# Attention over graph edges: VectorE's steps regrouped, GpSimd's product held until a named step, two engine orders swapped

**Profiler page.** The page is one execution under the profiler, slowest core; times in us unless marked ns, Lnnn a source line. Parts: engine busy times, 40 slices in busy tenths (PEclk is TensorE's granted clock), DMA queues, the critical chain, the costliest instruction groups (busy, mean ns, idle before and its releaser), DMA issues. The chain is left out here.

```text
span 5219.6 us, 102507 instructions
## 1 busy us (share of the span) xinstructions
PE 3377.8 (65%) x17643; PEld 2297.6 (44%) x17644; DVE 3805.1 (73%) x11391; ACT 1168.9 (22%) x2421; POOL 3396.2 (65%) x2907
## 2 busy tenths in 40 slices
PE   5322222221477777556888788788877888777868
PEld 2111111111366666543555455455545555555547
DVE  7686555556688888786877777777777777777764
ACT  3100000001322222523222222222222222222221
POOL 3677777777334334004888888888777888878870
PEclk9655555555688888768999999999999999999989
DMA  6566666664466666437888888888888888888875
GB/s 186 174 192 193 194 194 193 193 191 127 100 150 152 149 150 142 140 98 207 183 178 181 178 179 180 180 178 181 179 177 177 182 177 178 180 176 182 179 148 155
DMA packets 714037, 891.76 MB, mean 171 GB/s; under 512 B 112381, under 2 KB 544481, under 8 KB 713726
## 3 DMA queue, kind: packets, MB, share of 16 engines
q0 software_dynamic: 217200, 396.10, 37.7%
q1 hardware_dynamic: 439758, 392.80, 26.5%
q10 hardware_dynamic: 56976, 101.87, 6.5%
HBM read 652.30 MB, written 238.06 MB: 171 GB/s over the span
## 5 line engine op out<-in xcount | busy, mean ns | idle before, releaser
L1623 POOL DMA_INDIRECT sums<-msg_bsum,k_sidx x831 | 1322.9, 1592 | 287.5 <-issue 236.4
L1760 PEld LDWEIGHTS msg_both_ps<-msg_onehot,msg_hid 128*128 128x128 f32 x3712 | 552.3, 206 | 1219.1 <-DVE msg_bsum L1667 694.4
L1637 POOL DMA_INDIRECT msg_ga<-ab,k_bsrc x832 | 828.1, 995 | 348.2 <-issue 202.0
L1773 PE MATMUL msg_pre_ps<-msg_rw,msg_lt 128*128 128x512 f32 x1856 | 1030.9, 639 | 9.0 <-DMA msg_rw<-ab 9.0
L1725 ACT ACTIVATE msg_low_ps<-msg_xs 128x512 f32<-128x512 f32 x928 | 558.0, 601 | 1989.2 <-DVE msg_xs L1694 1981.0
L680 POOL DMA_INDIRECT max_xe<-rows,l_index x832 | 810.4, 974 | 261.1 <-issue 253.1
L1760 PE MATMUL msg_both_ps<-msg_onehot,msg_hid 128*128 128x64 f32 x3712 | 616.9, 292 | 513.6 <-DVE msg_bsum L1667 501.0
L1704 DVE TENSOR_TENSOR msg_hid<-msg_xs,msg_low_ps 128x512 f32<-128x512 f32 x928 | 634.5, 684 | 90.2 <-ACT msg_low_ps L1725 71.2
L1762 PE MATMUL msg_both_ps<-msg_hid,msg_same 128*128 128x256 f32 x1856 | 654.5, 437 | 0.0
L1693 DVE TENSOR_TENSOR msg_xs<-msg_pre_ps,msg_ga 128x256 f32<-128x256 f32 x928 | 388.8, 419 | 363.3 <-issue 170.8
L1023 POOL TENSOR_TENSOR att_px<-l_outside,att_p 128x544 f32<-128x544 f32 x257 | 288.8, 1124 | 466.5 <-PE att_sum_ps L1129 415.8
(11 more groups left out here) (297 smaller groups left out, 4935.9 us busy)
## 6 DMA issues: line engine op xcount, KB each, us to landing
msg_rw<-ab SPq DMA_DIRECT2D x928, 128.0 KB
l_outside<-xe SPq DMA_DIRECT2D x1028, 72.0 KB, 2.7
xe<-max_xe SPq DMA_DIRECT2D x104, 576.0 KB, 3.1
max_src<-srcs ACTq DMA_DIRECT2D x104, 512.0 KB, 4.0
att_keyrow<-key ACTq DMA_DIRECT2D x257, 128.0 KB, 3.5
msg_lt<-in_efT SPq DMA_DIRECT2D x928, 32.0 KB
rows<-node_rows SPq DMA_DIRECT2D x50, 288.0 KB
max_begin<-begin ACTq DMA_DIRECT2D x104, 128.0 KB, 2.6
```

The costliest lines, as they stand in the source:

```text
L1623: pool.indirect_dma_start(T.sums[k % 2], bass.IndirectOffsetOnAxis(ap=K.sidx[:, k:k + 1], axis=0), bsum[:, (k + 1) % SB, :], None, compute ...
L1637: pool.indirect_dma_start(ga[:, (k + 1) % RB, :], None, T.ab, bass.IndirectOffsetOnAxis(ap=K.bsrc[:, k:k + 1], axis=0)).then_inc(s_ga[k % ...
L1760: pe.matmul(fwd_ps[u % 2][:, q * WIN:(q + 1) * WIN], hid[:, b % 2, u, HID + q * P:HID + (q + 1) * P], onehot[:, b, u, :], start=True, stop ...
L1773: pe.matmul(pre_ps[u % 2][:, :], lt[:, b, u, :], rw[:, b % 2, u, :], start=True, stop=True).then_inc(s_pre, 1)
```

**Starting point.**

| what | value |
|---|---|
| median of 3 runs | 5218.32 us |
| the profiled execution's own time | 5221.5 us |
| its span | 5219.6 us |
| first and last of the additions to `acc` (L1065) in the span | 1366.6 and 2094.2 us |
| VectorE busy, 1700 to 1800 us | 86.01 us of 100 |
| TensorE busy, 1700 to 1800 us | 76.52 us of 100 |
| GpSimd busy, 1700 to 1800 us | 39.16 us of 100 |
| ScalarE busy, 1700 to 1800 us | 28.15 us of 100 |
| granted TensorE clock, 1700 to 1800 us | 0.81 |
| GpSimd's product (L1023), 1400 to 2050 us | 229 times, mean 1125 ns |

**Reference program.**

```python
def rel_gat(W, a_s, a_d, b, mask):
    x = (node_inp @ W).reshape(N, H, D)
    es = jnp.einsum('nhd,hd->nh', x, a_s)
    ed = jnp.einsum('nhd,hd->nh', x, a_d)
    logit = jax.nn.leaky_relu(es[src] + ed[dst], NEG_SLOPE)
    ...
    p = jnp.exp(logit - mx[dst]) * mask[:, None]
    den = jax.ops.segment_sum(p, dst, num_segments=N)
    alpha = p / jnp.where(den > 0, den, 1.0)[dst]
    msg = alpha[..., None] * x[src]
    out = jax.ops.segment_sum(msg, dst, num_segments=N)
```

**Change tried.** VectorE's `select` becomes four functions, `terms`, `logits`, `slope` and `less`, and a tick runs in the order: `terms` of group t-3, `less` of group t-4, `logits` of t-3, `spread` of t-1, `slope` of t-3, then the four additions of group t-6 (before: t-7) one after another. The reduced terms `dv` get two buffers, and the common semaphore of these steps becomes three. GpSimd's product of group j also waits until the leaky step of group j+1 is done. ScalarE's tick becomes the exponential of t-4, `keep` of t-3, and the key load of t. TensorE's tick runs `sums` of t-5 ahead of `expand` of t-2.

```diff
--- before.py
+++ after.py
@@ -984,7 +984,7 @@
         xe = flat(K.outside[:, :, :])[:, 0:RG * U * XW].rearrange("p (b u c) -> p b u c", b=RG, u=U)
         keyrow = ph.sb("keyrow", [P, RG, U * P], BF16)
         keyT = ph.sb("keyT", [P, RG, U * P], BF16)
-        dv = ph.sb("dv", [P, U, S2])
+        dv = ph.sb("dv", [P, 2, U, S2])
         keyhot = ph.sb("keyhot", [P, RG, U, P])
         logit = ph.sb("logit", [P, U, H])
         leaky = ph.sb("leaky", [P, U, H])
@@ -996,8 +996,8 @@
         sum_ps = [[ph.ps(f"sum_ps{b}{q}", [P, 2, XR]) for q in range(U // 2)] for b in range(2)]
         s_xe = [ph.sem(f"xe{b}") for b in range(RG)]
         s_kr = [ph.sem(f"kr{b}") for b in range(RG)]
-        s_kh, s_hot, s_kT, s_dst, s_sc, s_arg, s_p, s_px, s_sum, s_acc = (
-            ph.sem(n) for n in ("kh", "hot", "kT", "dst", "sc", "arg", "p", "px", "sum", "acc"))
+        s_kh, s_hot, s_kT, s_dst, s_dv, s_lg, s_lk, s_arg, s_p, s_px, s_sum, s_acc = (
+            ph.sem(n) for n in ("kh", "hot", "kT", "dst", "dv", "lg", "lk", "arg", "p", "px", "sum", "acc"))
         block = ph.block()
         key = T.key.rearrange("(j u) e -> j (u e)", u=U)
 
@@ -1019,6 +1019,7 @@
                 pool.wait_ge(s_p, j + 1)
                 if past(j, 2):
                     pool.wait_ge(s_sum, (j - 1) * U)
+                pool.wait_ge(s_lk, min(j + 2, GROUPS) if isinstance(j, int) else j + 2)
                 settle(pool, K)
                 pool.tensor_tensor(px[:, b % 2, :, :].rearrange("p u (h s) -> p u h s", h=H),
                                    xe[:, b, :, 0:XR].rearrange("p u (h s) -> p u h s", h=H),
@@ -1029,7 +1030,7 @@
         @block.vector
         def _(dve):
 
-            windows = Windows(nc, dve, mybir.EngineType.DVE, K.reg_kw, KWINDOWS - 1, U, 2 * RG, 7)
+            windows = Windows(nc, dve, mybir.EngineType.DVE, K.reg_kw, KWINDOWS - 1, U, 2 * RG, 6)
 
             def spread(j, b):
                 dve.wait_ge(s_kr[b], filled(j, b, RG, 16))
@@ -1037,25 +1038,31 @@
                     dve.wait_ge(s_hot, j - RG + 1)
                 dve.tensor_scalar(keyT[:, b, :], keyrow[:, b, :], K.part1[:, 0:1], None, ALU.is_equal).then_inc(s_kT, 1)
 
-            def select(j, b, step):
-                if step == -1:
-                    dve.wait_ge(s_dst, j + 1)
-                    if past(j, 1):
-                        dve.wait_ge(s_arg, j)
-                    dve.tensor_reduce(dv[:, :, :], dst_ps[b % 2][:, :, :].rearrange("p u (t c) -> p u c t", t=TERMS),
-                                      AX.X, ALU.add).then_inc(s_sc, 1)
-                elif step == 0:
-                    dve.wait_ge(s_xe[b], filled(j, b, RG, 16 * U))
-                    dve.wait_ge(s_sc, j * 3 + 1)
-                    dve.tensor_tensor(logit[:, :, :], xe[:, b, :, XR:XW], dv[:, :, 0:H], ALU.add).then_inc(s_sc, 1)
-                elif step == 1:
-                    dve.wait_ge(s_sc, j * 3 + 2)
-                    dve.scalar_tensor_tensor(leaky[:, :, :], logit[:, :, :], SLOPE0, logit[:, :, :], ALU.mult, ALU.max).then_inc(s_sc, 1)
-                else:
-                    dve.wait_ge(s_sc, j * 3 + 3)
-                    if past(j, RG):
-                        dve.wait_ge(s_p, j - RG + 1)
-                    dve.tensor_tensor(arg[:, b, :, :], leaky[:, :, :], dv[:, :, H:S2], ALU.subtract).then_inc(s_arg, 1)
+            def terms(j, b):
+                dve.wait_ge(s_dst, j + 1)
+                if past(j, 2):
+                    dve.wait_ge(s_arg, j - 1)
+                dve.tensor_reduce(dv[:, b % 2, :, :], dst_ps[b % 2][:, :, :].rearrange("p u (t c) -> p u c t", t=TERMS),
+                                  AX.X, ALU.add).then_inc(s_dv, 1)
+
+            def logits(j, b):
+                dve.wait_ge(s_xe[b], filled(j, b, RG, 16 * U))
+                dve.wait_ge(s_dv, j + 1)
+                if past(j, 1):
+                    dve.wait_ge(s_lk, j)
+                dve.tensor_tensor(logit[:, :, :], xe[:, b, :, XR:XW], dv[:, b % 2, :, 0:H], ALU.add).then_inc(s_lg, 1)
+
+            def slope(j, b):
+                dve.wait_ge(s_lg, j + 1)
+                if past(j, 1):
+                    dve.wait_ge(s_arg, j)
+                dve.scalar_tensor_tensor(leaky[:, :, :], logit[:, :, :], SLOPE0, logit[:, :, :], ALU.mult, ALU.max).then_inc(s_lk, 1)
+
+            def less(j, b):
+                dve.wait_ge(s_lk, j + 1)
+                if past(j, RG):
+                    dve.wait_ge(s_p, j - RG + 1)
+                dve.tensor_tensor(arg[:, b, :, :], leaky[:, :, :], dv[:, b % 2, :, H:S2], ALU.subtract).then_inc(s_arg, 1)
 
             def add(j, b, u, w):
                 dve.wait_ge(s_sum, j * U + u // 2 * 2 + 2)
@@ -1066,17 +1073,23 @@
 
             def tick(t, h, has):
                 slot = lambda skew: (h - skew) % RG
-                if has(7):
-                    w = windows.of(t - 7, (h - 7) % (2 * RG))
-                for u in range(U):
-                    if has(7):
-                        add(t - 7, slot(7), u, w[u])
-                    if has(1) and u == U - 1:
-                        spread(t - 1, slot(1))
-                    if has(3):
-                        select(t - 3, slot(3), u - 1)
-
-            ticks(dve, GROUPS, 2 * RG, 7, tick)
+                if has(6):
+                    w = windows.of(t - 6, (h - 6) % (2 * RG))
+                if has(3):
+                    terms(t - 3, slot(3))
+                if has(4):
+                    less(t - 4, slot(4))
+                if has(3):
+                    logits(t - 3, slot(3))
+                if has(1):
+                    spread(t - 1, slot(1))
+                if has(3):
+                    slope(t - 3, slot(3))
+                if has(6):
+                    for u in range(U):
+                        add(t - 6, slot(6), u, w[u])
+
+            ticks(dve, GROUPS, 2 * RG, 6, tick)
             dve.wait_ge(s_acc, KSTEPS)
 
         @block.scalar
@@ -1099,7 +1112,7 @@
                     act.wait_ge(s_sum, (j - RG + 1) * U)
                 act.activation(keyhot[:, b, :, :], hot_ps[b % 2][:, :, :], ACT.Copy).then_inc(s_kh, 1)
 
-            pipeline(act, GROUPS, RG, [(4, keep), (5, exponentials), (0, load)])
+            pipeline(act, GROUPS, RG, [(4, exponentials), (3, keep), (0, load)])
 
         @block.tensor
         def _(pe):
@@ -1109,7 +1122,7 @@
                 w = windows.of(j, b)
                 pe.wait_ge(s_kT, j + 1)
                 if past(j, 2):
-                    pe.wait_ge(s_sc, (j - 1) * 3 - 2)
+                    pe.wait_ge(s_dv, j - 1)
                 for u in range(U):
                     last = pe.matmul(dst_ps[b % 2][:, u, :], keyT[:, b, u * P:(u + 1) * P],
                                      K.edm[:, ds(w[u], 1), :].rearrange("k a c -> k (a c)"), start=True, stop=True)
@@ -1129,7 +1142,7 @@
                     pe.matmul(sum_ps[b % 2][u // 2][:, u % 2, :], keyhot[:, b, u, :], px[:, b % 2, u, :],
                               start=True, stop=True).then_inc(s_sum, 1)
 
-            pipeline(pe, GROUPS, RG, [(2, expand), (5, sums)])
+            pipeline(pe, GROUPS, RG, [(5, sums), (2, expand)])
 
 
 def node_update(nc, K, T, acc):
```

**Outcome.** The kernel now needs 2.6% more time.

The changed kernel takes 5353.66 us (median of 4 runs, 5351.41 to 5354.5) against 5218.17 us before: a ratio of 1.0256, 95% interval 1.0238 to 1.0274, or 135.5 us more. The prediction said 5363 us and 5270 to 5425.

The account below looks back on a forecast made before the run. VectorE was taken to bound the attention, with the loop through the key load setting 3.35 us a group, 3.40 with register loads, against 2.84. 257 groups times 0.56 us is +145 us, so 5363 us, between 5270 and 5425.

Parts of the forecast that it names:

- The forecast of this loop: Attention, VectorE and ScalarE: subtraction through key load to compare and back takes 6.7 us for two ticks, 3.35 us a group.
- The 4.4 us: Attention: time from VectorE's subtraction through `keep` and the key load's landing to the compare, about 4.4 us.
- the whole 597 ns of ScalarE's copy out of PSUM: ScalarE's tick: `keep`, 597 ns, now stands between subtraction and key load, which were 0.43 us apart.
- The landing: Key load's DMA in the attention: from issue to landing takes 3.4 us.
- a little more: VectorE's register loads in the attention: they add a little to the loop's 3.35 us a group; fully exposed, 3.6 us.
- The forecast 3.40 us: Attention: time a group after the change, the loop's 3.35 us and a little for register loads, against 2.84 before.
- the +145 us: Attention: the whole added time, 257 groups times 0.56 us (3.40 less 2.84), giving 5363 us.
- a landing of 2.9 us with the register loads hidden: Key-load loop, milder case: 3.15 us a group, 5298 us.
- the stalls vanish: VectorE's SBUF steps beside GpSimd's product: the change removes their stall; the leaky step averaged 512 ns against a like step's 0.18 us.
- the regrouped VectorE work "about cancels": VectorE in the attention: four dependent additions, about 0.5 us each, about cancel the gain from removed stalls.
- The prediction's 2.7 us of VectorE for a group: Attention: VectorE's estimated time a group with additions, reduction and small steps, 2.7 us against 2.84 before.
- the prediction's way to the faster side: Attention: load issued early enough, stalls gone in full, additions overlapping: 2.55 us a group, 5144 us; faster by over 0.2%: 8%.

**Why the change cost 135 us, and where the prediction held.**

**The main cause is the place of the key load.** Each engine works in ticks, one group of edges a tick. The change moved the subtraction, VectorE's last step for a group before the exponential, one tick behind the group's other steps, and it moved ScalarE's exponential of group t-4 ahead of the key load of group t. So the load can only be issued once VectorE's tick t has made its subtraction, and VectorE needs the key row for its compare in tick t+1. Measured in the changed kernel: 4.00 us from subtraction to compare and 2.26 us from a compare to the next tick's subtraction, 6.26 us for two ticks. With the key load alone moved to the front of ScalarE's tick, and all else left as changed, the kernel took 5238.17 us in place of 5353.66 us; VectorE's wait before the compare fell from 80.8 to 1.3 us in 650 us. With the same late load put into the kernel before, by moving the exponential two groups ahead, the time rose from 5216.6 to 5501.0 us (one run), and the time for a group was the loop's: 3.91 us in the timeline, 3.92 us over the stage.

**TensorE's clock is not in this loop.** The granted clock fell from 0.81 to 0.67 in 1700 to 1800 us, but none of the loop's steps from subtraction to compare runs on TensorE, and VectorE's additions waited for TensorE's sums for 4.0 us in 650. No run separates the clock from the time; with the load at the front it was 0.77 and the time nearly back.

**The forecast of this loop held, with terms off that offset one another.** The prediction said that subtraction, exponential, copy, load, landing, compare and additions form a loop of 6.7 us for two ticks (4.4 us to the compare and 2.3 us back). One pair of ticks measured 6.26 us, and the means over the ticks that waited are 3.90 and 2.25 us, 6.15 us. The 4.4 us put the whole 597 ns of ScalarE's copy out of PSUM between exponential and load. That term was mis-sized: the load was issued 0.62 us after the subtraction, not about 1.0 us, since ScalarE's queue issues the DMA at 1704.27 us while the copy still runs until 1704.63 us. The trace of the kernel before already showed such an issue, at 1704.76 us, ahead of the end of the exponential in front of it at 1704.78 us. The landing was taken as 3.4 us; its median was 3.2 us, and 3.38 us passed from issue to compare in the ticks shown.

In the other direction, VectorE's register loads were called "a little more", 0.05 us a group. That term was mis-sized too. VectorE loads 32 registers once in eight groups, which takes 2.10 us, with some 2.5 us of idle time. A tick without this load lasted 3.04 us on average, from one subtraction to the next, and a tick with it 5.8 us: 0.34 us a group, to give the 3.385 us measured. VectorE's wait for the key row, the only slack in a tick behind which to hide it, averaged 0.54 us. The forecast 3.40 us thus met the measured 3.385 us partly by luck, and the +145 us the measured +135.5 us. Two sums were slightly off besides: 257 times 0.56 us is 144 us, and a landing of 2.9 us with the register loads hidden gives 3.10 us a group, about 5285 us, and not 3.15 us and 5298 us. Nor did the engine wait for the key row in every tick: it did in 144 of 192.

**That the stalls vanish held.** The leaky step went from 512 to 185 ns, the logit from 372 to 192 ns, the compare from 416 to 353 ns: 0.57 us of VectorE's instruction time a group, 147 us over 257 groups. The product now runs beside the additions, which read PSUM and SBUF, and these are not held: 296 ns at the median, 298 ns at most. With the product's wait for the leaky step taken out alone, the compare rose to 607 ns and the kernel to 5391.29 us. In one tick of that run, a compare that began 0.28 us into a product of 1.11 us took 0.98 us and ended 0.15 us behind it. The Trainium skill, page "SBUF — State Buffer", section "SBUF: two separate sides", says that VectorE and GpSimd share one pair of ports as an exclusive lock, which a VectorE step in a two-port mode, or with two SBUF inputs (this one only against a GpSimd step that reads SBUF), and a GpSimd step hold for a whole instruction. The trace agrees: that compare lasted 0.98 us in place of 0.35 us.

**That the regrouped VectorE work "about cancels" held, a little to the wrong side.** With the key load at the front, and so without its wait, the changed kernel is still 0.43% (0.29 to 0.58%) slower than before: 2.928 us a group against 2.838. The prediction's 2.7 us of VectorE for a group was 2.63 us in the ticks without a register load, as against 2.61 us before. The sum of VectorE's instruction means fell by 0.55 us a group, so the gaps between instructions, and overlap that was lost, took all of that back. What stands in the trace of that run for it is the row of additions: the four of one tick start at 1701.61 us and end at 1703.31 us, 1.70 us for 4 x 0.296 = 1.18 us of work, as each reads what the last one wrote. Before, other steps stood in those gaps.

The 0.09 us a group that is left stands in the ticks with a register load, which take 5.18 us in place of 4.48 us: 0.70 us, once in eight. In those ticks of the kernel before, the leaky step took 0.18 us and the compare 0.35 us: there was no stall to remove, while the row of additions costs its gaps in every tick. This split was read from the traces and not tried by a run of its own.

**What the prediction's way to the faster side needed came true in one half only.** It wanted the key load issued early enough and additions that overlap, for 5144 us. The first was made true with the load at the front, and gave 5238 us. The additions still took 1.68 us a tick on average; if they overlapped down to the 1.18 us of their own durations, the 0.50 us saved would by estimate cover the 0.38 us that 2.93 us a group stands above that forecast's 2.55 us, but no run tried it.

**TensorE's order has at most a small part.** With expansion ahead of sums again, as before the change, the kernel took 5346.22 us, 7.4 us below the changed one, with intervals that overlap.

**What to carry to other kernels.**

When stages of a software pipeline are shifted, follow each DMA issue as well as each buffer: an issue that stands behind a computing instruction in the same queue inherits everything that instruction waits for. Count the ticks from what releases it to its use, and compare them with issue plus landing; here one tick of about 2.9 us (its length with the load at the front) had to cover 4 us. Put a prefetch ahead of the waits of its tick when it does not depend on them.

**What was not expected of the hardware.**

ScalarE's queue issues a DMA while its engine still computes: load at 1704.27 us, the copy ahead of it in program order from 1704.03 to 1704.63 us.

The trace put VectorE's idle time of some 2.5 us once in eight groups down to TensorE's expansion. With TensorE's order undone the same time stayed (58.3 and 60.8 us in 650 us) and was named "issue". A load of registers in VectorE's own queue stands in it each time, 24 times of 2.10 us: one ran from 1698.4 to 1700.5 us, and the expansion that the trace names ended at 1700.49 us too.

The time of such a load went with the number of registers: 0.30 us for the 4 that SyncE's queue loads a group, 1.10 us for TensorE's 16 in four groups, 2.10 us for VectorE's 32 in eight, medians over 650 us.
